# Order of v's projection and the last values in a cross attention

**Profile.** The page is one execution under the profiler, slowest core; times in us unless marked ns, Lnnn a source line. Parts: engine busy times, 40 slices in busy tenths (PEclk is TensorE's granted clock), DMA queues, the critical chain, the costliest instruction groups (busy, mean ns, idle before and its releaser), DMA issues. The chain is left out here.

```text
span 3379.9 us, 60387 instructions
## 1 busy us (share of the span) xinstructions
PE 2786.5 (82%) x21176; PEld 1994.9 (59%) x21176; DVE 1816.4 (54%) x5841; ACT 1327.1 (39%) x3034; POOL 300.0 (9%) x328
## 2 busy tenths in 40 slices
PE   7998898697689998994787878982899879789875
PEld 5776565596567775652555655652677656555532
DVE  3556455302245565557886774555222356577864
ACT  5776443121256664541113434541222123344433
POOL 0000210000000002000001002113010020011010
PEclk9999999555799999996888989995899989899975
DMA  2000200122200000001001000001010000000000
GB/s 98 1 0 1 71 19 0 75 100 100 89 20 1 0 0 28 1 0 39 0 0 43 1 6 4 0 0 34 6 49 27 1 14 0 7 10 7 7 1 25
DMA packets 26108, 75.00 MB, mean 22 GB/s; under 512 B 11083, under 2 KB 12371, under 8 KB 21207
## 3 DMA queue, kind: packets, MB, share of 16 engines
q1 hardware_dynamic: 25942, 72.89, 6.0%
HBM read 70.78 MB, written 2.10 MB: 22 GB/s over the span
## 5 line engine op out<-in xcount | busy, mean ns | idle before, releaser
L2555 DVE SCALAR_TENSOR_TENSOR x_res<-l2f_ps_y,l2f_by_e,x_res 128x256 f32<-128x256 f32 x128 | 55.9, 478 | 235.5 <-PE l2f_ps_y L2411 235.5
L1298 DVE CUSTOM_DVE_ANT_0 l1a_s_sb<-l1a_ps_s,causal 128x128 f32<-128x128 f32 (+1 forms) x256 | 76.0, 353 | 106.5 <-PE l1a_ps_s L1150 106.4
L820 DVE CUSTOM_DVE_ANT_0 l0x_masked<-l0x_pair,l0x_table 128x256 f32<-128x256 f32 x256 | 90.8, 420 | 63.5 <-PE l0x_pair L540 62.9
L820 DVE CUSTOM_DVE_ANT_0 l1x_masked<-l1x_pair,l1x_table 128x256 f32<-128x256 f32 x256 | 90.7, 420 | 59.2 <-PE l1x_pair L540 58.8
L1288 DVE TENSOR_TENSOR l0a_s_sb<-l0a_s_sb,causal 128x512 f32<-128x512 f32 x64 | 44.7, 699 | 127.9 <-ACT l0a_s_sb L1229 127.9
L1243 ACT ACTIVATE l1a_p_sb<-l1a_s_sb,l1a_row_min 128x128 f32<-128x128 f32 (+1 forms) x256 | 112.5, 444 | 0.2
L2925 ACT ACTIVATE l3x_e<-l3x_pair 128x1024 f32<-128x1024 f32 x64 | 62.3, 1022 | 113.6 <-PE l3x_pair L2826 113.6
L2411 PE MATMUL l2f_ps_y<-l2f_out_part,l2f_put 128*128 128x256 bf16 x768 | 90.0, 280 | 7.4 <-POOLq L2337 4.9
L824 DVE TENSOR_REDUCE l2x_peak<-l2x_pair 128x4 f32<-128x1024 f32 x64 | 75.4, 1220 | 37.5 <-PE l2x_pair L540 36.1
L2376 PE MATMUL l2f_ps_x<-l2f_pick,l2f_x_part 128*128 128x256 bf16 x768 | 87.4, 277 | 8.0 <-DVEq L2548 8.0
L2796 PE MATMUL l3x_pair<-l3x_qz,l3x_kz 32*128 32x256 f32 x1024 | 77.8, 412 | 16.3 <-DVE arena L2963 7.5
(11 more groups left out here) (746 smaller groups left out, 7046.2 us busy)
## 6 DMA issues: line engine op xcount, KB each, us to landing
l0f_w<-in_l0f_w_first SPq DMA_DIRECT2D x16, 1024.0 KB, 6.7
l0f_w<-in_l0f_w_second SPq DMA_DIRECT2D x8, 1024.0 KB, 5.8
l2f_wd<-in_l2f_wd SPq DMA_DIRECT2D x8, 768.0 KB
arena<-in_l0f_w_slot SPq DMA_DIRECT2D x2, 2048.0 KB, 8.0
arena<-in_l2f_wu SPq DMA_DIRECT2D x4, 682.0 KB
arena<-in_l2a_rpb SPq DMA_DIRECT2D x1, 2144.0 KB
l2a_rpb_t<-in_l2a_rpb_t SPq DMA_DIRECT2D x1, 2144.0 KB, 9.0
ctx_t<-in_ctx_t SPq DMA_DIRECT2D x1, 2048.0 KB, 16.9
```

The costliest lines, as they stand in the source:

```text
L820: last = dve.tensor_tensor_reduce(masked[:, 2 * half + j, cols], src[:, j, cols], tab, 1.0, -3e38, ALU.add, ALU.max, peak[t % 2][:, i, at: ...
L1298: last = dve.tensor_tensor_reduce(s_sb[t % 2][:, j, cols], ps_s[j][:, cols], core.causal[:, i, 0:KEYS[i]], 1.0, 3e38, ALU.add, ALU.min, ro ...
```

**Old kernel.**

| what | value |
|---|---|
| median of 3 runs | 3369.58 us (3362.53 to 3375.19) |
| the profiled execution's own time | 3381.59 us |
| its span | 3379.9 us |
| granted TensorE clock, mean | 0.882 |
| TensorE (PE) busy | 2786.5 us (82%) |
| VectorE (DVE) busy | 1816.4 us (54%) |
| ScalarE (ACT) busy | 1327.1 us (39%) |
| GpSimd (POOL) busy | 300.0 us (9%) |

**Task.**

```python
Q = _split_heads(query @ Wq + bq, B)
K = _split_heads(key @ Wk + bk, B)
V = _split_heads(value @ Wv + bv, B)
energy = jnp.einsum('bhqd,bhkd->bhqk', Q, K) / scale
energy = jnp.where(mask == 0, jnp.asarray(NEG_INF, energy.dtype), energy)
attention = jax.nn.softmax(energy, axis=1)
x = jnp.einsum('bhqk,bhkd->bhqd', attention, V)
x = x.transpose(0, 2, 1, 3).reshape(B, -1, D_MODEL)
return x @ Wo + bo
```

**Patch.** In TensorE's turn, `project_v(m)`, which at t = 0 stood behind `values(m, par, t)`, is issued ahead of it. Nothing else is changed.

```diff
                     if t == 3 and of_batch(m, -1):
                         scores(m + 1, 1 - par, 0)
-                    values(m, par, t)
                     if t == 0 and of_batch(m, 1):
                         project_v(m)
+                    values(m, par, t)
```

**Predicted.** The prediction put TensorE's wait for VectorE's scaling on the path in the last cross attention: six times 2.4 us, about 14 us, plus some 2 us from the clock, off 3369.6 us. It forecast 3354 us, between 3340 and 3372.

**Outcome.** New time over old: 0.9965, so close to no change.

The kernel after took 3358.33 us as the median of 18 runs (3350.66 to 3368.54), the kernel before 3369.97 us in 18 runs (3360.32 to 3382.17). The ratio is 0.9965, with a 95% interval of 0.9953 to 0.9977: 11.8 us faster, between 7.8 and 15.8 us.

A forecast was written before the change was run, and what follows sets the result against it.

The forecast's parts named there:

- The wait is filled: In turns 3 to 8, v's projection, about 3.1 us at the high clock, fills TensorE's 2.39 us idle before the values.
- The size per turn: Each of turns 3 to 8 wins about 2.4 us, together about 14 us; their waits may be half of 30.5 us.
- The clock: Some 2 us more from TensorE's clock, granted 0.79 in the stretch with the gap; whether it stays high was open.
- The sum: Over the whole kernel, about 14 us from six waits and some 2 us from the clock: 3369.6 less 16 us.
- VectorE does not set these turns: In the last cross attention VectorE waits for TensorE's output rows: 3.43 us in one turn, 33.4 us in eight.
- The way to be slower: In each of six turns, projection waits for ScalarE's x, holding back ready values: some 3 us, 3388 us; slower 0.05.

**Why the prediction was right, and where it was off.**

**The main cause.** The kernel became 11.8 us faster (ratio 0.9965, 0.9953 to 0.9977), and two things that begin at the same wait account for it. In six of the eleven turns of the last cross attention, turns 3 to 8, TensorE has two pieces of work in a row: the values (probabilities times v for the batch three turns back, L2848), which wait for VectorE to scale the exponentials, and the projection of v for a later batch, which does not. With the projection issued first, the traces show that TensorE's idle time ahead of the values was filled, which won 9.3 to 10.1 us over the six turns (2.2, 2.1, 2.1, 1.5, 1.5 and 0.0 to 0.8 us; for turn 5 the 2.1 us of turn 4 are put in). Another 6.2 us came from turn 5, where the clock no longer fell: the turn took 43.3 us in both traces of before and 35.0 us in both of after. That makes 15.5 to 16.3 us, at the upper edge of what the timed runs allow (7.8 to 15.8 us) or just above it. The stages as wholes were 13.6 and 17.0 us shorter in the two pairs of traces, since the clock at their beginnings and ends also differs from one execution to the next, which is worth 1 to 3 us.

**The wait is filled: right.** The prediction said that the projection needs nothing of what the values wait for, that the PSUM tile it writes is free just as the idle time begins, and that the length of the wait becomes the gain. A filler that moved no work showed the place to be free: with 1.7 us of products of no use put into the wait, turns 3 and 4 kept their 37.1 us. With half of the projection moved they took 35.4 us, with all of it 35.0 us. With the filler put ahead of the moved projection they took 36.6 us: the room was used up.

**The size per turn: the step that missed.** "Six times 2.4 us is about 14 us" took the wait of one turn for all, and the prediction put the six waits at perhaps half of all waits of the values for VectorE (30.5 us). They were 2.38, 2.32 and 2.39 us in turns 3 to 5, but 1.70 and 1.47 us in turns 6 and 7, and none is shown in turn 8: 10.3 us, a third. The gain was 9.3 to 10.1 us. A little is also lost at the front: where the wait was 2.32 us, 2.09 us were won. About half of the difference is the 0.11 us between the end of the scores (3063.71 + 1.17) and the projection's start, which came when ScalarE had x out of the PSUM tile. From its first product to the next work the projection took 6.2 us at the low clock (3113.63 to 3119.81 us before), not 5.8, and 3.4 us at the high one (3064.99 to 3068.36 us after), not 3.1. Counted from the start of the scores, the products of queries and keys just ahead, the values came 1.2 us later than before (4.65 against 3.48 us in turn 4), not under 1 us.

**The clock: right in direction, too small.** The prediction allowed 2 us and left open whether the clock stays up without the wait. It was 6.2 us in the traces: 13.28 us at a granted clock of 0.51 before, 1.00 through the whole turn after. The filler, which only closes the wait and moves no work, removed the same 6.1 us. So the fall belongs to the wait and not to the order of the work.

**The sum: in part luck.** Some 4 us too much for the waits and 4 us too little for the clock cancel: 16 us were forecast, and 15.5 to 16.3 us are what the terms measure. The runs show 11.8 us. What makes the difference is not shown. The program ahead of this stage alone differed by 4.1 and 5.9 us between two traces of one kernel; and if turn 5 kept its clock in some of the timed executions of before, that too would make the gain smaller.

**VectorE does not set these turns: right.** The prediction had VectorE waiting for TensorE's output rows. It waited 3.43 us for them before and 1.74 us after in turn 4. Had VectorE set the turn, the filler ahead of the moved projection would have been free; it cost 1.7 us.

**Earlier v: not on the path.** Another explanation is that ScalarE, which copies v out of PSUM, gets it sooner. It does, but before the change, too, it had copied v and then waited 0.82 us for TensorE's products in turn 4 before it could go on with the exponentials (0.58 us after), so v was not what held it. With half of the projection moved it had v sooner as well and still waited 0.82 us. That is read from the traces; no run changed it by itself.

**The way to be slower did not come.** The prediction's rival had the projection wait for ScalarE's copy of x and hold back values that were ready. In turn 4 the projection started 0.04 us after that copy ended. In turn 8, where no wait was shown, the new order cost nothing.

**What to carry to other kernels.**

Where an engine waits in program order for one producer, and independent work stands right behind the wait, issue that work first; what it wins in a turn is the smaller of the wait and the work, less what the work's own inputs and buffers cost. Read the wait in every turn, not in one. Test it in both directions: work of no use put into the wait must be free, and the same work put into the new order must be paid.

**What was not expected of the hardware.**

A wait of 2.39 us on TensorE cost 6.2 us on top of itself, because the clock fell within it (granted 0.88 over the wait, 0.51 over the 13.28 us behind it). Waits of 2.38 and 2.32 us in the two turns before had no such effect, and yet the fall came in the same turn of two executions. It did not come there in any of the five traces in which the wait was closed, or closed but for 0.52 us; why turn 5 and not turn 3 or 4 was not tested. Later in the stage the values have two longer waits, of 4.2 and 5.1 us, which the change does not touch; behind both, in all seven traces, the 16 products of the values took 1.7 to 2.0 us, not 1.1 (in the kernel before the granted clock was 0.76 over the wait of 4.21 us and 0.52 over the 5.00 us behind it).

The Trainium skill, "TensorE: Matmul & The Clock Gate", section "HAM oscillation — how this bites in real kernels", describes TensorE waiting between bursts of products, dropping to the lower clock and starting the next burst slow. The waits in the example of that section of the Trainium skill last about 3 to 5 us. This case's trace agrees with the course, with the 16 products of the values in 1.96 us behind the wait of turn 5 and in 1.09 us behind that of turn 4, but shows it after a wait of 2.39 us.

VectorE's scaling of the exponentials lasted longer where it ran beside GpSimd's work. Beside GpSimd's copy for the next v (1.60 us) the scaling took 2.77 us in turn 5 with the filler in the wait; with half of the projection moved, the copy fell beside a maximum that VectorE takes from PSUM and lasted 0.61 us, and the scaling behind it 2.36 us. VectorE waits afterwards for the output rows in these turns, so no time is put down to that. The scaling that the values wait for took 2.98 us beside GpSimd's product of the mask (2.60 us) and 2.36 us without, which is most of the difference between the waits of 2.39 us in turn 5 and 1.70 us in turn 6. Spans on GpSimd are rough, and no run moved its work by itself.
